# Unread products in the first steps, root links ahead of the subtractions, xT between the statistics of C and of X, and the ones in single rows

### What does this kernel compute?

```python
def _ada_ln(x, c, W_ss, b_ss):
    mu = jnp.mean(x, axis=-1, keepdims=True)
    var = jnp.mean((x - mu) ** 2, axis=-1, keepdims=True)
    h = (x - mu) / jnp.sqrt(var + EPS)
    ss = jax.nn.silu(c) @ W_ss + b_ss
    scale, bias = jnp.split(ss, 2, axis=-1)
    return (1.0 + scale)[:, None, :] * h + bias[:, None, :]
...
xq = _ada_ln(x_q, t_vec, Wss_q, bss_q)
xkv = _ada_ln(x_kv, t_vec, Wss_kv, bss_kv)
q = (xq @ Wq + bq).reshape(B, Lq, nh, dh)
kv = (xkv @ Wkv + bkv).reshape(B, Lkv, 2, nh, dh)
k = kv[:, :, 0]
v = kv[:, :, 1]
scores = jnp.einsum('bqhd,bkhd->bhqk', q, k) / jnp.sqrt(jnp.float32(dh))
attn = jax.nn.softmax(scores, axis=-1)
out = jnp.einsum('bhqk,bkhd->bqhd', attn, v).reshape(B, Lq, H)
return x_q + (out @ Wp + bp)
```

### What does the change do?

- GpSimd runs root_links of group t+3 ahead of both subtractions instead of between rest and last_part. It computes XB one step later (group t+1 in step t), right after the last parts and ahead of the maxima's rounding, and the load of the next X now waits for it.
- ScalarE takes the exponential of slot 7 between the normalisation of C and that of X.
- VectorE scales xT ahead of the statistics of X instead of behind them.
- KS becomes one tile with the ring as a dimension. The ones are written by four DMAs of one row each, for all four ring places, from 64 rows of head_ones of 1 KB, instead of four DMAs of four rows each from 32 rows of 2 KB.
- TensorE issues more unread products (occupied, each 128 x 128 by 128 x 512 in bf16 into O1): ahead of the first transposes, after the scale products, ahead of the waits for normalised inputs in the first steps, twice ahead of every S of step 0, and ahead of the first wait for the maxima in step 1.

```diff
@@ -104,7 +104,7 @@
         bp_all = sb("bp_all", [P, H])
         ident = sb("ident", [P, P])
         ident_b = sb("ident_b", [P, P], bf16)
-        head_ones = sb("head_ones", [64, GB, 2, L], bf16)
+        head_ones = sb("head_ones", [2 * 64, GB // 2, 2, L], bf16)
 
         cnd = sb("cnd", [P, H])
         sig = sb("sig", [P, H])
@@ -134,7 +134,7 @@
         kspread = sb("kspread", [P, 3, GB, 2, L], bf16)
 
         QS = [sb(f"QS{i}", [P, HP, COLS], bf16) for i in range(RING)]
-        KS = [sb(f"KS{i}", [P, HP, GB, 2 * L], bf16) for i in range(RING)]
+        KS = sb("KS", [P, RING, HP, GB, 2 * L], bf16)
         VB = [sb(f"VB{i}", [P, GB, HP, VC]) for i in range(RING)]
 
         nmax = sb("nmax", [P, 2, HP, NP])
@@ -279,14 +279,15 @@
             sp.dma_start(wp[:, :], Wp).then_inc(wp_in, 16)
             sp.dma_start(bp_all[:, :], bp.partition_broadcast(P)).then_inc(bp_in, 16)
             sp.wait_ge(ones_ready, 1)
-            for i in range(RING):
-                sp.dma_start(KS[i][SROWS:AROWS, :, :, :],
-                             head_ones[2 * HP:6 * HP, :, :, :]).then_inc(kones_in, 16)
+            for r in range(4):
+                sp.dma_start(KS[SROWS + r:SROWS + r + 1, :, :, :, :],
+                             head_ones[64 * (r // 2):64 * (r // 2) + 64, :, :, :]).then_inc(kones_in, 16)
 
             def step(t, ring, load, norm, prep, maxima, early, late):
                 def load_inputs():
 
                     sp.wait_ge(bstat_ready[0], t + 4)
+                    sp.wait_ge(xb_ready, t + 1)
                     sp.dma_start(C[:, ring], c_g[t + 4]).then_inc(c_in, 16)
                     sp.dma_start(X[:, ring], x_g[t + 4]).then_inc(x_in, 16)
 
@@ -296,7 +297,7 @@
                         sp.wait_ge(kspread_ready[part], t + 3)
                         for term in range(TERMS):
                             if K_TERMS[term] == part:
-                                sp.dma_start(KS[(ring + 2) % RING][term:SROWS:TERMS, :, :, :],
+                                sp.dma_start(KS[term:SROWS:TERMS, (ring + 2) % RING, :, :, :],
                                              kspread[:, part, :, :, :]).then_inc(k_in[part], 16)
 
                 def q_stack(part):
@@ -327,7 +328,7 @@
             sp.wait_ge(y_ready, GROUPS)
             sp.dma_start(o_g[GROUPS - 1], Y[:, :, :]).then_inc(y_out, 16)
             sp.wait_ge(y_out, 16 * GROUPS)
-            sp.wait_ge(kones_in, 16 * RING)
+            sp.wait_ge(kones_in, 16 * 4)
 
         @block.gpsimd
         def _(pool):
@@ -393,14 +394,22 @@
                                                 ALU.subtract).then_inc(lo_ready[i], 1)
 
 
+                if norm and maxima:
+                    root_links(t + 3)
                 rest(1)
                 rest(0)
-                if norm and maxima:
-                    root_links(t + 3)
                 last_part(1)
                 last_part(0)
                 if t == -2:
                     root_links(2)
+                if 0 <= t + 1 < GROUPS:
+                    if t == -1:
+                        pool.wait_ge(bp_in, 16)
+                    if since(t, 3):
+                        pool.wait_ge(y_ready, t - 2)
+                    nc.gpsimd.tensor_tensor(XB[:, (ring + 1) % RING], X[:, (ring + 1) % RING],
+                                            bp_all[:, :].unsqueeze(1).to_broadcast([P, NP, H]),
+                                            ALU.add).then_inc(xb_ready, 1)
                 if maxima:
 
                     pool.wait_ge(max_done[HP - 1], t + 1)
@@ -419,16 +428,6 @@
                         pool.wait_ge(y_out, 16 * (t - 2))
                     nc.gpsimd.tensor_tensor(Y[:, :, :], YP[:, :, :], XB[:, (ring - 2) % RING],
                                             ALU.add).then_inc(y_ready, 1)
-                if prep:
-
-                    if late:
-                        pool.wait_ge(y_ready, t - 1)
-                    if t == -2:
-                        pool.wait_ge(bp_in, 16)
-                    nc.gpsimd.tensor_tensor(XB[:, (ring + 2) % RING], X[:, (ring + 2) % RING],
-                                            bp_all[:, :].unsqueeze(1).to_broadcast([P, NP, H]),
-                                            ALU.add).then_inc(xb_ready, 1)
-
             steps(pool, step)
 
         @block.scalar
@@ -536,8 +535,9 @@
                 exp_of_slot(6)
                 if norm and maxima:
                     normalised_c()
+                exp_of_slot(7)
+                if norm and maxima:
                     normalised_x()
-                exp_of_slot(7)
                 if late:
                     act.wait_ge(yp_done, t - 1)
                     if since(t, 3):
@@ -573,8 +573,8 @@
                 ins.then_inc(meanvar_ready, 1)
 
             for h2 in range(2):
-                nc.vector.memset(head_ones[32 * h2:32 * h2 + 32, :, h2, :], 1.0)
-                ins = nc.vector.memset(head_ones[32 * h2:32 * h2 + 32, :, 1 - h2, :], 0.0)
+                nc.vector.memset(head_ones[64 * h2:64 * h2 + 64, :, h2, :], 1.0)
+                ins = nc.vector.memset(head_ones[64 * h2:64 * h2 + 64, :, 1 - h2, :], 0.0)
             ins.then_inc(ones_ready, 1)
 
             dve.wait_ge(cond_exp, 1)
@@ -681,19 +681,18 @@
                         maximum(slot)
 
 
+                if t == -2:
+                    row_stats(2, 2, X, x_in, 0, 0)
+                    row_stats(2, 2, X, x_in, 0, 1)
+                    await_row_stats(2)
+                if prep:
+                    scaled(t + 2, C_ps if early else T_ps[0], xT[:, :], 0, xT_done, q_done, 1, xT_ready)
+                if t == -2:
+                    mean_and_variance(2)
                 if norm and maxima:
                     row_stats(t + 3, (ring + 3) % RING, X, x_in, 0, 0)
                     row_stats(t + 3, (ring + 3) % RING, X, x_in, 0, 1)
                     await_row_stats(t + 3)
-                if t == -2:
-                    row_stats(2, 2, X, x_in, 0, 0)
-                    row_stats(2, 2, X, x_in, 0, 1)
-                    await_row_stats(2)
-                if prep:
-                    scaled(t + 2, C_ps if early else T_ps[0], xT[:, :], 0, xT_done, q_done, 1, xT_ready)
-                if t == -2:
-                    mean_and_variance(2)
-                if norm and maxima:
                     mean_and_variance((ring + 3) % RING)
                 maximum_of_slot(0)
                 if prep:
@@ -754,6 +753,7 @@
                                      ident_b[:, :].unsqueeze(1).to_broadcast([P, 4, P]), start=True, stop=True)
 
             pe.wait_ge(ident_ready, 2)
+            occupied(-4, 6)
             pe.wait_ge(silu_ready, 1)
             nc.tensor.transpose(A_ps[:, 0:B], sil[:, :], ident[:, :]).then_inc(silT_done, 1)
             pe.wait_ge(ss_in, 16 * 2)
@@ -762,6 +762,7 @@
                 ins = nc.tensor.matmul(C_ps[:, a * B:(a + 1) * B], wss[:, a // 2, a % 2 * H:(a % 2 + 1) * H],
                                        silT[:, :], start=True, stop=True)
             ins.then_inc(ada_done, 1)
+            occupied(-4, 4)
             pe.wait_ge(w_in, 16 * N_W)
             pe.wait_ge(w_ready, 1)
             pe.wait_ge(ada_ready, 1)
@@ -776,7 +777,7 @@
                 elif prev:
                     pe.wait_ge(exp_done[j + 6], g)
                 for b in range(GB):
-                    ins = nc.tensor.matmul(T_ps[j % 2][:, b * L:(b + 1) * L], KS[ring][0:AROWS, j, b, :],
+                    ins = nc.tensor.matmul(T_ps[j % 2][:, b * L:(b + 1) * L], KS[0:AROWS, ring, j, b, :],
                                            QS[ring][0:AROWS, j, b * L:(b + 1) * L], start=True, stop=True)
                 ins.then_inc(st_done[j], 1)
 
@@ -797,6 +798,8 @@
             def step(t, ring, load, norm, prep, maxima, early, late):
                 def scores_q(j):
 
+                    if t == 0:
+                        occupied(t, 2)
                     if j >= 2:
                         pe.wait_ge(max_done[j - 2], t + 1)
                     elif early:
@@ -806,7 +809,7 @@
                             c = (2 * n + b) * L
                             ins = nc.tensor.matmul(
                                 S_ps[j % 2][64 * b:64 * b + 64, n * 2 * L:(n + 1) * 2 * L],
-                                QS[ring][0:SROWS, j, c:c + L], KS[ring][0:SROWS, j, 2 * n + b, :],
+                                QS[ring][0:SROWS, j, c:c + L], KS[0:SROWS, ring, j, 2 * n + b, :],
                                 start=True, stop=True)
                     ins.then_inc(s_done[j], 1)
 
@@ -816,11 +819,13 @@
                         if j == 0:
                             if t >= GROUPS - 2:
                                 occupied(t, 8)
+                            elif t == 1:
+                                occupied(t, 4)
                             pe.wait_ge(m_in, 16 * t)
                         elif t >= GROUPS:
                             occupied(t, 1)
                             if not late:
```

(15 more changed lines are left out.)

### What does the profiler show before the change?

The page is one execution under the profiler, slowest core; times in us unless marked ns, Lnnn a source line. Parts: engine busy times, 40 slices in busy tenths (PEclk is TensorE's granted clock), DMA queues, the critical chain, the costliest instruction groups (busy, mean ns, idle before and its releaser), DMA issues.

```text
span 310.1 us, 11690 instructions
## 1 busy us (share of the span) xinstructions
PE 267.5 (86%) x4681; PEld 209.7 (68%) x4681; DVE 241.9 (78%) x637; ACT 196.5 (63%) x418; POOL 166.3 (54%) x217
## 2 busy tenths in 40 slices
PE   1771664798999999999998999999999998999993
PEld 1530543385868696868696868787878787778782
DVE  7876589468999999898989898989898796646121
ACT  2463745275959596868686777777787874344440
POOL 7848664433757574748484847475756563020111
PEclk9998676579999999999999999999999999999999
DMA  6749999994888888897988897989885969110111
GB/s 173 194 53 213 223 230 215 197 228 104 196 218 192 199 211 187 207 222 187 217 197 203 201 203 201 204 211 205 208 201 134 202 149 207 30 40 4 41 36 34
DMA packets 57286, 52.54 MB, mean 169 GB/s; under 512 B 7056, under 2 KB 44816, under 8 KB 57232
## 3 DMA queue, kind: packets, MB, share of 16 engines
q1 hardware_dynamic: 57232, 51.79, 72.7%
HBM read 9.05 MB, written 4.19 MB: 43 GB/s over the span
## 4 chain that ended last, share of the span: by engine, by line
PE 34%; DVE 21%; POOL 17%; issue 13%; ACT 7%; DMA 6%; POOLq 1%; SPq 0%; DVEq 0%; ACTq 0%
PE O L792 8%; DVE bstat L561 7%; POOL rstd L354 6%; PE T L779 5%; PE S L807 4%; PE bankC L870 4%; POOL parts L392 4%; POOL qk_res L384 4%; PE bankA L880 4%; ACT XN L442 3%; DVE kspread L653 3%; DVE xT L632 3%; DMA QS<-nmaxT 3%; DVE cT L632 2%; ACT parts L462 2%
## 5 line engine op out<-in xcount | busy, mean ns | idle before, releaser
L660 DVE TENSOR_REDUCE nmax<-S 128x8 f32<-128x512 f32 x128 | 86.2, 685 | 19.9 <-PE S L807 18.8
L454 ACT ACTIVATE E<-T 128x512 f32<-128x512 f32 x128 | 75.8, 593 | 40.6 <-PE T L779 32.1
L792 PE MATMUL O<-VB,E 128*64 128x18 f32 x2048 | 81.2, 212 | 0.1
L792 PEld LDWEIGHTS O<-VB,E 128*64 128x64 f32 x2048 | 71.1, 138 | 14.2 <-issue 11.2
L384 POOL TENSOR_TENSOR qk_res<-qk,parts 128x512 f32<-128x512 f32 x32 | 37.1, 1160 | 48.2 <-ACT parts L462 48.2
L779 PE MATMUL T<-QS,KS 100*128 100x64 bf16 x1024 | 52.0, 195 | 5.3 <-ACT E L454 3.5
L807 PE MATMUL S<-KS,QS 96*64 96x128 bf16 x1024 | 52.6, 230 | 2.7 <-DVE nmax L660 2.7
L653 DVE COPY kspread<-parts 64x512 bf16<-64x512 bf16 x96 | 45.5, 474 | 11.9 <-PE T L779 3.9
L807 PEld LDWEIGHTS S<-KS,QS 96*64 96x64 bf16 x1024 | 35.2, 113 | 23.1 <-issue 16.1
L779 PEld LDWEIGHTS T<-QS,KS 100*128 100x128 bf16 x1024 | 39.6, 99 | 12.6 <-ACT E L454 4.8
L462 ACT ACTIVATE parts<-qk 128x512 bf16<-128x512 f32 x32 | 20.0, 626 | 36.4 <-DVE qk L641 36.4
(11 more groups left out here) (74 smaller groups left out, 334.5 us busy)
## 6 DMA issues: line engine op xcount, KB each, us to landing
KS<-kspread SPq DMA_DIRECT2D x96, 256.0 KB, 5.1
QS<-parts SPq DMA_DIRECT2D x96, 128.0 KB, 4.9
C<-in_ctx_dram SPq DMA_DIRECT2D x16, 256.0 KB, 3.6
X<-in_x_dram SPq DMA_DIRECT2D x16, 256.0 KB, 4.0
out_dram<-Y SPq DMA_DIRECT2D x16, 256.0 KB, 2.9
QS<-nmaxT SPq DMA_DIRECT2D x16, 32.0 KB
KS<-head_ones SPq DMA_DIRECT2D x4, 64.0 KB
wss<-in_L_xcond_Wss_q_dram SPq DMA_DIRECT2D x1, 128.0 KB, 3.2
```

Of the source, the lines that this page charges most:

```text
L454: nc.scalar.activation(E[:, j % 2, :], T_ps[j % 2][:, :], ACT.Exp, scale=SCALE).then_inc(exp_done[j], 1)
L660: nc.vector.tensor_reduce(nmax[:, :, j, :].rearrange("p h n -> p n h"), S_ps[j % 2][:, :].rearrange("p (n h k) -> p n h k", n=NP, h=2), AX ...
L792: ins = nc.tensor.matmul(O_ps[half][64 * b:64 * b + 64, at:at + VC], E[:, j % 2, (2 * n + b) * L:(2 * n + b + 1) * L], VB[ring][:, 2 * n + ...
```

### How long did it take before?

| what | value |
|---|---|
| time, median of 2 runs | 312.77 us (312.5 to 313.04) |
| the profiled execution: its own time, its span | 311.91 us, 310.1 us |
| busy: TensorE, VectorE, ScalarE, GpSimd | 267.5, 241.9, 196.5, 166.3 us |
| from 60 to 70 us: TensorE busy, its granted clock | 9.22 us, 0.67 |
| from 100 to 150 us: TensorE's granted clock | 1.00 |
| chain that ended last, shares: TensorE, VectorE, GpSimd, ScalarE, DMA | 34%, 21%, 17%, 7%, 6% |

### Did it help?

New time over old: 1.0112, so slower.

The changed kernel takes 1.0112 times the time of the kernel before, with a 95% interval of 1.0057 to 1.0167: about 3.5 us more. The median of all its 11 runs is 321.09 us (314.55 to 337.75), that of the 10 runs of the kernel before beside them 313.77 us. The ratio rests on the four runs from 314.55 to 317.66 us, whose mean granted clock was 0.960 to 0.969, while the profiled execution took 326.29 us at 0.929, so its trace shows the main loss larger than the ratio holds it.

A forecast was written before the change was run, and what follows sets the result against it. TensorE and VectorE were taken to bind together in the steady steps, and transfers before 60 us. From 312.8 us, 5 (steady steps), 2 (start) and 1 (ones) were subtracted: 304.8 us, range 298 to 311.

The forecast's parts named there:

- fall into idle time of GpSimd: GpSimd in steady steps: root links ahead of the first subtraction use idle time, freeing more than VectorE's 1.2 us idle a step.
- the 5 us of gain in the steady steps: TensorE's two gaps closed: 0.5 us a step over about 13 steps with preparation, 6 us, of which 5 taken.
- additions over another spread: VectorE's spread: earlier parts bring GpSimd's long additions over another spread and lengthen it; no size given.
- the two gaps: TensorE in a steady step: 0.23 us before T (last exponential) and 0.30 us before k (xT) can be saved.
- The warmer start: TensorE at 60 to 70 us, clock 0.67: the unread products should give about 2 us there.
- The ones: Transfers of the ones for KS before 60 us: 64 pieces per row use more engines; 3 us if not row-limited, 1 taken.
- my doubt that the four target rows are the limit: Transfers of the ones for KS: the four target rows themselves may limit the rate, and then nothing is won.
- delay the first stacks by some 8 us: Start, strongest way to the other side: the ones block all sixteen engines; with the lengthened spread, about 320 us.
- The other half of that fear: Steady steps: the lengthened spread eats the steady gain; with the first stacks delayed, it ends at about 320 us.

### Why was the prediction wrong?

I had forecast 304.8 us in a range of 298 to 311; the kernel became 1.1% slower than before, about 316.

**The main cause: with the root links ahead of the subtractions TensorE's clock falls to half in the steady steps.** The root links are GpSimd's short chain to the reciprocal root of the variance; the subtractions are its long operations that split q and k into parts. With this move alone added to the kernel that has the new products, the ratio to the kernel before went from 0.9928 to 1.0905 (310.4 to 344.9 us). With this move alone taken out of the changed kernel, it went from 1.0112 to 1.0001, at a step of the same length at full clock (16.05 against 16.04 us). Of the six kernels with the root links ahead, the changed one among them, four had a mean clock of 0.883 to 0.904 in their lowest run and the other two 0.949 and 0.950; the three kernels with the new products and the root links between the subtractions stayed at 0.965 to 0.981. In the changed kernel's trace the falls cost 14.6 us of 324.4. In the runs behind the ratio they cost 3.4 to 4.8 us by estimate: these have a mean of 316.4 us, the kernel with the root links back took 313.0, and the traced steps without the falls would give 311.6.

The parts add up as a ladder of ratios. The products alone gave 0.9928; with the ones in single rows and the new order of xT, statistics and exponential 0.9963; with XB moved as well 1.0001; with the root links ahead too, which is the whole change, 1.0112. The middle stages together lost what the products had gained. The size of a stage depends on the others: the root links cost 1.1% here and nearly 10% when they were added to the products alone.

**The failed step: that the moved root links "fall into idle time of GpSimd", and the 5 us of gain in the steady steps that I counted on it.** At full clock the ten steps after the start lose 2.4 us instead (a step takes 16.04 us, not 15.77). These 7.4 us and the falls make up the 11.6 us between 304.8 and 316.4, to within a microsecond. The root links wait for the mean and variance, which the same change put behind xT: these now end 2.14 us after xT starts, not 1.24. So the root links end at 89.78 us, 0.56 us after the rounded k was ready, and the subtractions run late and back to back over two spreads (VectorE's pairs of copies into kspread). One copy takes 0.28 to 0.29 us alone and 1.14 beside a long addition or subtraction of GpSimd; from the chain that ended last in the changed kernel:

```profile
89.72 0.28 DVE kspread L653
90.03 1.14 DVE kspread L653
```

VectorE's busy time per step rose from 14.55 to 15.05 us, the division of the output came later, and TensorE waited 0.39 us for it (ON). Added to the kernel with the products, the root links ahead lengthened the step by themselves, from 15.78 to 16.22 us. Put back alone in the changed kernel they did not shorten it (16.05 us), and there a spread lay beside the last subtraction and XB in its new place and took 2.38 us; with XB put back too the step was 15.87 us. So the longer step is for the most part GpSimd's order as a whole. I had written that additions over another spread would lengthen it, and put no price on it in the sum.

The Trainium skill, "SBUF — State Buffer", section "Who interferes with whom", says that VectorE and GpSimd contend for one shared pair of ports, as an exclusive lock. The trace agrees: 0.28 against 1.14 us for the same copy.

**Closing the two gaps was worth nothing.** I had counted 0.5 us a step for TensorE's waits for xT and for the last exponential. They were 3.3 and 2.4 us in ten steps of the kernel before, and they are gone; a wait for ON, 3.5 us in nine, took their place, and VectorE had more to do in a step. With all of GpSimd's order put back and the order of X kept, both gaps were closed too, TensorE waited 3.8 us for ON, and the step was 15.87 us, still not under 15.77.

**The warmer start came as forecast.** I took 2 us for the products ahead of the steady steps; added alone, they gained 1.9 us at the start and 2.3 us in all (ratio 0.9928).

**The ones show no clear gain; I took 1 us.** The first wait for k's stack ended at 28.09 us instead of 28.52. But in the traces of the seven kernels with the ones in single rows it ended at 28.05 to 29.00 us, in the three without at 28.52 to 28.79, so 0.4 us is no more than the scatter. From 14 to 17 us nearly all engines were busy and moved no more than 56, 32 and 27 GB/s, which fits my doubt that the four target rows are the limit. I had feared that engines held by the ones would delay the first stacks by some 8 us: they were held, but the wait for the first stack ended within half a microsecond of before. The other half of that fear, the lengthened spread, is what happened.

The Trainium skill's page "SBUF — State Buffer", section "Door 1: The DMA port swizzle", puts partitions 96 to 99 on one port of 27.2 GB/s. Before the change the trace agrees (25 to 31 GB/s for 7 us), and after it at first (32 and 27 GB/s); the tail at 7 GB/s lies under what one port's limit explains.

**What stays open** is why the clock falls. The pause ahead of the transposes of ON does not seem to be it: with the middle spread behind the second division the pause was gone in the one trace, and three of four runs still had a mean clock of 0.949 to 0.958 instead of 0.982. The wait of 0.39 us for ON stands in the kernel with the root links back too, where nothing fell in the steady steps. Nor is a low clock bound to one order: the kernel before, with the colder start, had runs with a mean clock down to 0.901, though no trace shows where. The Trainium skill, "TensorE: Matmul & The Clock Gate", section "A second HAM failure mode: psum-queue depth-cycling", ties repeated falls to short pauses between groups of products. Here the wait for ON is nearly the same in the changed kernel (3.5 us in nine times) and with GpSimd's order back (3.8 us in ten), and only in the former did the clock fall in the steady steps, so no run shows such pauses as the cause.

### What carries over to other kernels?

A short operation moved out of the chain isn't free because its engine is idle there: ask when its input comes and what its engine does next, and lay the engine's long operations against those of the other engine that slow down beside them. Read the granted clock over the whole span before you explain a longer time by waits, and take the clock of every run, not of the one profile. Test a bundle's parts singly, in both directions: here one part was worth 0.7%, another, added to it, cost some 10%, and with the rest beside it that other part cost only 1.1%.

### What did the runs show that I had not expected?

The clock fell to half in the middle of dense work: in the microsecond of the first fall TensorE was busy all of 1.00 us, in the one ahead 0.61, and in whole steps ahead of it 15.5 of 16.0. It stayed down for over 13 us while TensorE was busy without a break, and such a step took 19.8 us instead of 16.0. The kernel whose TensorE is busy for less of a step (15.20 of 16.05 us, with the root links back) kept its clock, so the busy share doesn't order them.

Nearly all DMA engines writing into single rows were, after the first microsecond (56 GB/s), hardly faster than a fifth to a third of them into four rows each: 32 and 27 GB/s from 15 to 17 us against 25 to 31.
